# Two weight casts held back to the second norm's sums, the last two to the ends of the first two expert blocks

## What was changed

The last two of the 33 casts ahead of the scatter wait until all 16 sums of the second norm have been made. The two casts behind the scatter wait until the fourth product of block 0 and of block 1 is done (`p_c` counts 4 per block). The number of casts and their order stay.

```diff
@@ -433,6 +433,9 @@
             for n in range(NFIRST):
+                if n == NFIRST - 2:
+
+                    g.wait_ge(sm["v_add"], NT)
                 cast(n)
             g.wait_ge(sm["g_cast"], 16 * (NFIRST + 1))
@@ -444,7 +447,9 @@
             last_row = g.to_reg((E - 1) * NCH * 128 - 1)
+
             for n in range(NFIRST, (E - 1) * NCH // 4):
+                g.wait_ge(sm["p_c"], 2 * NTT * (n - NFIRST + 1))
                 cast(n)
```

## What the kernel has to compute

```python
def _expert_ffn(x, w1, b1, w2, b2, wg, bg, w3, b3):
    x1 = jnp.einsum('bsh,hf->bsf', x, w1) + b1
    x2 = jnp.einsum('bsh,hf->bsf', x, w2) + b2
    z = x1 * x2
    s = jax.nn.silu(jnp.einsum('bsf,fg->bsg', z, wg) + bg)
    return jnp.einsum('bsg,gh->bsh', s, w3) + b3
...
logits = jnp.einsum('bsh,he->bse', x, gate_w) + gate_b
topv, topi = jax.lax.top_k(logits, TOPK)
probs = jax.nn.softmax(topv, axis=-1)
for e in range(E):
    we = jnp.sum(probs * (topi == e), axis=-1)
    out = out + we[..., None] * _expert_ffn(x, w1[e], ...)
...
x = x + _L0_attn_ref(_layernorm(x, axis=-1), L0_attn_qkv_weights)
x = x + _L0_ffn_ref(_layernorm(x, axis=-1), ...)
```

## Where the time went without the edit

| | before |
|---|---|
| profiled execution's own time | 3578.48 us |
| its span, slowest core (4) | 3576.4 us |
| spans of the other cores | 3516.7 to 3563.9 us |
| PE busy | 2975.9 us, 83% |
| matmuls of the expert blocks (L660, L674, L698), 23 blocks | 651.5 + 657.1 + 341.0 us |
| casts to `scr_w`, L424 | x35, 4096 KB each, median 39.9 us from issue to landing |
| weight pieces from `scr_w`, L355, experts 0 to 6 | x140, 1024 KB each |
| weight pieces from the f32 table, L453, expert 7 | x20, 1024 KB each, median 85.0 us to landing |

### Its profile

The page is one execution under the profiler, slowest core; times in us unless marked ns, Lnnn a source line. Parts: engine busy times, 40 slices in busy tenths (PEclk is TensorE's granted clock), DMA queues, the critical chain, the costliest instruction groups (busy, mean ns, idle before and its releaser), DMA issues.

```text
span 3576.4 us, 65054 instructions; the slowest of 8 cores (3516.7 to 3576.4 us)
## 1 busy us (share of the span) xinstructions
PE 2975.9 (83%) x23228; PEld 1911.6 (53%) x23228; DVE 1217.3 (34%) x1911; ACT 1093.0 (31%) x1698; POOL 428.6 (12%) x467
## 2 busy tenths in 40 slices
PE   3888999999999988220699998599999999999970
PEld 2543434444444333020578886388778877888760
DVE  6465565656556575040111111011111111111114
ACT  3144444544554456230112221022122211222110
POOL 1000000000000000002000000032233223322212
PEclk8999999999999999655899999699999999999995
DMA  9999999999999989968999999915828552860029
GB/s 221 154 152 130 111 123 122 112 130 110 127 110 125 111 120 116 165 230 162 263 332 327 329 326 249 186 33 179 306 79 312 177 210 81 297 210 19 28 63 328
DMA packets 144630, 622.67 MB, mean 174 GB/s; under 512 B 37258, under 2 KB 54154, under 8 KB 101296
## 3 DMA queue, kind: packets, MB, share of 16 engines
q0 software_dynamic: 60992, 346.61, 54.1%
q1 hardware_dynamic: 71184, 247.80, 21.3%
q10 hardware_dynamic: 12160, 24.12, 2.3%
HBM read 886.33 MB, written 221.53 MB: 310 GB/s over the span
## 4 chain that ended last, share of the span: by engine, by line
PE 76%; DMA 7%; DVE 6%; issue 5%; another core or an unknown queue 3%; SPq 1%; ACT 1%; DVEq 0%; ACTq 0%; POOLq 0%
PE psB L674 18%; PE psA L660 18%; PE psC L698 9%; PE acc L590 6%; PE ring L565 5%; PE ring L543 4%; DVE pm L772 4%; PE ring L515 3%; PE ring L532 3%; PE ring L571 3%; PE ring L523 2%; PE ring L576 1%; DMA xrow<-scr_xd 1%; DMA qT<-qT 1%
## 5 line engine op out<-in xcount | busy, mean ns | idle before, releaser
L772 DVE TENSOR_REDUCE pm<-ring 128x1 f32<-128x1024 f32 (+3 forms) x640 | 670.0, 1062 | 366.5 <-PE ring L543 205.2
L1021 ACT ACTIVATE pT<-ring 128x1024 bf16<-128x1024 f32 (+3 forms) x640 | 572.5, 896 | 483.5 <-PE ring L571 270.9
L660 PE MATMUL psA<-xT,wbuf 128*128 128x256 bf16 x5888 | 651.5, 273 | 45.9 <-DMA wbuf<-scr_w 38.8
L674 PE MATMUL psB<-z_sb,wbuf 128*128 128x256 bf16 x5888 | 657.1, 273 | 7.6 <-DMA wbuf<-scr_w 7.3
L660 PEld LDWEIGHTS psA<-xT,wbuf 128*128 128x128 bf16 x5888 | 576.3, 98 | 122.2 <-issue 49.9
L674 PEld LDWEIGHTS psB<-z_sb,wbuf 128*128 128x128 bf16 x5888 | 575.5, 98 | 75.3 <-issue 8.3
L1074 ACT ACTIVATE x2t<-psA,bias 128x256 bf16<-128x256 f32 x368 | 174.2, 474 | 996.4 <-PE psA L660 975.5
L469 POOL DMA_INDIRECT wbuf<-scr_w,idxw x300 | 298.1, 994 | 760.4 <-PE psB L674 285.9
L698 PE MATMUL psC<-wbuf,s_sb 128*128 128x512 bf16 x1472 | 341.0, 385 | 47.4 <-DMA wbuf<-scr_w 47.4
L946 DVE SCALAR_TENSOR_TENSOR z_sb<-psA,bias,x2t 128x256 bf16<-128x256 f32 x368 | 177.8, 484 | 511.3 <-PE psA L660 477.4
L590 PE MATMUL acc<-pT,vS 128*128 128x512 bf16 (+3 forms) x1280 | 341.9, 351 | 0.0
(11 more groups left out here) (133 smaller groups left out, 1686.2 us busy)
## 6 DMA issues: line engine op xcount, KB each, us to landing
scr_w<-wtab POOLq DMA_DIRECT2D x35, 4096.0 KB, 39.9
wbuf<-scr_w SPq DMA_DIRECT2D x140, 1024.0 KB, 33.6
scr_y<-y_sb SPq DMA_DIRECT2D x92, 256.0 KB, 3.2
wbuf<-wtab POOLq DMA_DIRECT2D x20, 1024.0 KB, 85.0
xst<-x_seq SPq DMA_DIRECT2D x32, 512.0 KB, 6.9
scr_xd<-zero_sb ACTq DMA_DIRECT2D x1, 11776.0 KB, 233.6
xrow<-scr_xd ACTq DMA_DIRECT2D x23, 512.0 KB
scr_att<-att SPq DMA_DIRECT2D x32, 256.0 KB, 24.1
```

Source lines behind the costliest of these rows:

```text
L660: ins = t.matmul(ps[j][:, 0:TB], wb[:, o:o + 128], x[:, hc * TB:(hc + 1) * TB], start=(hc == 0), stop=(hc == HC - 1))
L674: ins = t.matmul(psB[j][:, 0:TB], wbuf[8 + gc // 2][:, o:o + 128], z_sb[:, f * TB:(f + 1) * TB], start=(f == 0), stop=(f == FC - 1))
L772: v.tensor_reduce(p4[:, a % 4, h, b:b + 1], ps[:, :].rearrange("p (r f) -> p r f", r=2)[:, :, 0:w], AX.XY, ALU.max).then_inc(sm["v_m"], 1)
L1021: a.activation(pT[(n - 1) % NPB][:, :].rearrange("p (r f) -> p r f", r=2)[:, :, c0:512], ps[:, :].rearrange("p (r f) -> p r f", r=2)[:, :, ...
```

## A guess before measuring

DMA engines bound the norm, GpSimd's order the scatter, DMA engines the expert blocks. +6 us for the scatter and -18 to 0 for the blocks were taken as -6, giving 3570 us, range 3540 to 3600.

## Measured

Slower: a run takes 1.4% more time than it did.

The changed kernel takes 3619.64 us (median of 20 runs), the kernel before 3573.51 us (median of 20). The ratio is 1.0135, 95% interval 1.0112 to 1.0158: the change makes the kernel slower by 1.35%, about 48 us.

The account below looks back on a forecast made before the run.

Parts of the forecast that it names:

- Three resources in turn: Whole kernel: DMA engines feed the second norm, GpSimd's program orders the scatter, DMA engines feed the expert blocks from 1641 us.
- The sums would be ready 41 us earlier: Second norm: with no cast in flight, inputs take 51 us from 1465, last sum near 1520 instead of 1561.3.
- The two casts then take 84 us: GpSimd ahead of the scatter: two casts of 41 to 43 us still follow the sums, 1520 + 84 = 1604.
- So the scatter 6 us late: Scatter: starts at 1604 against 1598, the norm's 40 us turning into a wait, about 6 us worse.
- Block 0 68 us earlier: Behind the scatter: casts no longer delay the first weights, block 0 near 1660 instead of 1727.6.
- Each cast takes 37 us from the weight loads, 20 of the 74 covered by pieces ahead: Blocks 1 and 2: each returning cast takes some 37 us, perhaps 20 covered in all, TensorE stalls some 50 us.
- The DMA engines' work is the same, so the second half costs nothing or gains up to 18 us: Blocks from 1641 us until expert 7's weights are in: engines full, same work, so -18 to 0 us.
- The slow side: Slow case: casts slower beside the sums' stores, scatter 15 us late, no lead survives, half-clock stalls 10 us more; 3600 us.

## Review

### Why the prediction was wrong

**The cause.** The change makes the kernel 48 us slower through two losses, each of which costs over 20 us when its half of the change runs alone. First, it holds back two casts of 39 to 46 us until the second norm's sums are ready, and the scatter waits for both: it starts 22.6 us later on the mean of the cores, while the DMA engines stand idle beside the end of the attention (share 0.04 instead of 0.91 between 1410 and 1460 us). With this half of the change alone the kernel took 3592.6 and 3592.5 us against 3569.0. Second, the two casts moved to the ends of blocks 0 and 1 stop TensorE for 27 and 34 us in the blocks behind them; block 0's early start pays for that, but more weight pieces of expert 6 are then still outstanding in block 6, when expert 7's casts begin, and are passed by them. With this half alone the kernel took 3590.7 us (a single time) against 3569.0: 12.4 of expert 6's 20 pieces were outstanding at the first request for expert 7 instead of 9.0, and block 7 started 23.2 us late although block 6 had been 7.6 us early. In the profile after the change the scatter is 22.6 us late and block 7 34.4 us.

**Three resources in turn.** The prediction named the DMA engines at the norm, GpSimd's program order at the scatter, and the DMA engines behind it. The traces bear that out for the scatter and for the blocks; at the norm the DMA engines set when the first inputs arrive, and the sums behind them are paced as told next.

**The sums would be ready 41 us earlier.** Wrong in size: it was 27.5 us on the slowest core and 24.9 us on the mean. The step that failed took the transfer time of all inputs, 16.8 MB at 331 GB/s from 1465 us, as the end of the stage. On the slowest core the loads began at 1468 us and the last of the four groups of inputs landed at 1523.7; the last sum was ready 10.2 us behind it. From the arrival of the second group on, the sums end 35.4 us later in both kernels (1525.9 to 1561.3, and 1498.5 to 1533.9): there the work of VectorE, ScalarE and TensorE per group paces them, a little behind the loads, whose groups land some 13 us apart. The prediction had also taken the arrival at 1525.9 for the first group; the first sum starts at 1513.6 and this was the second group.

**The two casts then take 84 us.** Right: 86.2 us on the slowest core (46.7 and 39.5 from issue to issue).

**So the scatter 6 us late.** The mechanism was right and the sum was 16.5 us short: 22.5 us on the slowest core, 13.9 of it from the sums' term. The rest is the release and the casts. The cast before the held ones was issued in another place in the two executions (1373.5 and 1379.9 us), so single microseconds are not to be read here. That two held casts are one too many was tried: with only one held, the scatter started 12.6 us earlier than before, and that change to the changed kernel brought its time back to a ratio of 0.9994 (0.9963 to 1.0025).

**Block 0 68 us earlier.** With the scatter in its old place it was so: 67.8 us with the second half alone; in the change 52.5 us on the slowest core, since the scatter was late.

**Each cast takes 37 us from the weight loads, 20 of the 74 covered by pieces ahead.** Near: the two stops are 26.8 and 33.8 us on the slowest core, 60.6 in all, where some 50 were forecast (74 less 20 is 54).

**The DMA engines' work is the same, so the second half costs nothing or gains up to 18 us.** This is the step that turned a small loss into a large one. The work is the same: on core 4 the engines moved 199.3 MB between 1580 and 2400 us, before and with the second half alone, and were busy for some 715 us in both. But TensorE does not wait for the last byte of that work; it waits for expert 6's last pieces, and 18 of expert 7's 20 casts are issued before the last of these has landed, as block 6 frees buffers. What those casts have moved by then shortens nothing later: from block 7 to the end took 1271 us before and 1273 us with the second half alone, on the mean of the cores. Block 6's stretch grew from 115.0 to 145.8 us, and its second phase (the third product), which had waited 1.3 us for pieces, waited 18.5 us. When expert 7's pieces were plain copies in place of casts, the same move of the two casts cost 12.1 us instead of 21.9 between the scatter and block 7, again inside block 6, where the stretch grew from 72.8 to 95.1 us. So expert 7's casts, by being casts, are shown to be behind about 10 of the 22 us. For the other 12 no run removed expert 7's transfers, but the landings in the traces give their size: 3.8 more pieces of expert 6 were outstanding at the first request for expert 7, and beside its plain copies each took 3.4 us longer, by my estimate 13 us in all. With casts the same count is 3.4 pieces at 6.5 us, 22 us.

**The range.** Forecast were 3570 us and a range of 3540 to 3600. The slow side had been put at 3600 us by a scatter 15 us late and lost lead with it. Its two causes are those that came. But two casts of 37 us with no lead are 6 us more than the 68 us of block 0's early start, which that sum left out, and the lead was priced at nothing lost beyond its own use, where its loss in block 6 cost some 20 us more. The measured 3619.64 us lies outside.

**What is left.** The profiled executions show 24.8 us on the slowest core and 31.6 us on the mean of the cores, the timed runs 48 us. The two halves run alone add up to 45 us in the timed runs (23.5 and 21.7). The profiled execution of the change was one of its quickest, 3602.8 us where the median is 3619.64, and that of the kernel before was a little slow, 3578.5 where the median is 3573.51; which stage grows in the other executions of the change stays open. Behind the scatter the second half cost less in the change itself: from the scatter to block 7 took 697.6 us, against 680.4 with the first half alone and 685.9 before.

### What to carry to other kernels

Work held back from a busy stretch must fit ahead of the next thing in its own queue: count what stands between the release and that next thing, and leave in place what was covered elsewhere. Here one held cast fitted and two did not, and the 50 us that the DMA engines sat idle beside the attention were the price. When a resource is full for a whole phase, an equal total does not make two orders equal: ask which transfer the engine waits for, and which later ones are issued ahead of its arrival on another queue.

### What the runs showed of the hardware

A cast in flight leaves little for the weight loads, although the queues of both have work. DMA queues of core 4 after the change, 1755 to 1795 us (packets, MB, share of 16 engines' time; q0 carries the cast, q1 the loads):

```profile
DMA packets 411, 5.64 MB, mean 141 GB/s; under 512 B 23, under 2 KB 23, under 8 KB 135
...
q0 software_dynamic: 128, 4.19, 87.0%
q1 hardware_dynamic: 170, 1.20, 11.6%
```

The two queues passed a similar number of packets, but a packet of the cast held an engine for 4.35 us (87.0% of 16 x 40 us over 128) and one of the loads for 0.44 us. So the loads moved 1.20 MB in 40 us, where the core moves 331 GB/s without a cast. The Trainium skill, "DMA: Bandwidth & Descriptors", section "Queues, rings and completion order", says that an engine takes turns between the queues that have work, a packet at a time; the similar packet counts and the very unequal shares agree with it.

A stop of TensorE costs a little more than its length: after the 33.8 us stop, the first 128 matmuls of that phase took 16.67 us, ahead of it 128 of the same kind took 13.97 us. In the window around the stop the granted clock was between its levels on the mean of a slice and 0.50 (1.2 GHz) in the slice in which TensorE did nothing:

```profile
1860.00:1880.00 20.00, 6.11 (x56) 5.22 (x54) 1.93 (x4) 1.90 (x4) 0.00 (x0) 0.78 0.94 124
1880.00:1900.00 20.00, 0.00 (x0) 0.00 (x0) 0.00 (x0) 0.00 (x0) 0.00 (x0) 0.50 0.92 169
1900.00:1920.00 20.00, 19.82 (x159) 16.72 (x160) 3.87 (x8) 4.26 (x9) 0.00 (x0) 0.86 1.01 322
```
